# All routed tiles in layer one's program, shared experts' sums weighted at the end, twelve result slots

### What does this kernel compute?

```python
# conditioned mixture: one expert by type, two shared experts, a gate for each sequence
s0 = relu(x @ swi[0]) @ swo[0];  s1 = relu(x @ swi[1]) @ swo[1]
eo = relu(x @ wi[type]) @ wo[type]
gate_in = concat([eo[:, 0], s0[:, 0], s1[:, 0]])
w = softmax(relu(gate_in @ g1) @ g2)              # 3 weights for each of 128 sequences
c = eo * w[:, 0] + s0 * w[:, 1] + s1 * w[:, 2]
# attention (16 heads of 8) on layernorm(c), residual, layernorm, top 2 of 8 experts
c = c + attention(layernorm(c)) @ w_o + b_o
h = layernorm(c);  topv, topi = top_k(h @ gate_w + gate_b, 2)
out_e = relu(h @ W1[e] + b1[e]) @ W2[e] + b2[e]   # FF = 512
x = x + c + sum over the two chosen experts of softmax(topv) * out_e
```

### What does the change do?

- The shared experts' input is turned once, unweighted. Both experts use it. Each expert's second product is made with the hidden values as the stationary operand, so that the sum comes out token by token, and VectorE applies the gate's weight to it (`middle` for the first expert, `mix` for the second) together with the type expert, which GpSimd weights. `sums` and `turn_back` are gone.
- The gate, which ran ahead of the loop, runs in the loop's round before the first chunk.
- `deal` is cut into six pieces placed between VectorE's early tiles; the rows that clear each region's end are written by SyncE alone.
- The program `experts` is gone. Its 48 tiles run as tiles 24 to 71 of the `..._row` functions, odd ones on a second set of banks (`second_banks`). VectorE weights their bias, where GpSimd did.
- Results have twelve slots (`XR`) instead of three. The orders of work of all engines are rearranged around this; most of the diff is such reordering and is cut here.

```diff
-XR = 3
+XR = 12
...
-        experts(nc, sb, pb, sem, ident, expert_of_tile, row_of_tile, row_low, row_high, rows_dram, y_dram, biases, bT)
...
+        def second_banks(t):
+            return t >= AT and t % 2 == 1
+
+        def va(t):
+            return pgh[0] if second_banks(t) else pz[0]
...
+                    if t == AT:
+                        sp.wait_ge(dealt, 2)
+                        sp.wait_ge(tail_sent, 16 * E)
+                        for q in range(RB):
+                            sp.wait_ge(sent[q], 16 * 2 * SB * len(range(q, NB, RB)))
...
+                for e in range(E):
+                    clear_end(e)
+                for t in range(AT - 4, ET):
+                    load_row(t)
...
-                    pool.tensor_tensor(xb[:, m], x1t[:, tiles_of(i), :],
-                                       wtok[:, tiles_of(i), m + 1:m + 2].to_broadcast([P, SB, D]), ALU.mult).then_inc(xb_made, 1)
+                    pool.tensor_tensor(ew[:, i % 2], eo[:, i % 2], wtok[:, tiles_of(i), 0:1].to_broadcast([P, SB, D]), ALU.mult)\
+                        .then_inc(ew_made, 1)
...
-                def turn_back(i):
-                    pe.wait_ge(yT_made, i + 1)
-                    claim("turns")
-                    for u in range(SB):
-                        last = nc.tensor.transpose(pt_[:, u * D:(u + 1) * D], yT[:, u * P:(u + 1) * P], ident[:])
-                    last.then_inc(y_turned, 1)
-                    free["turns"] = (c_made, i + 1)
+                        free["y"] = (c_made, i + 1) if m else (mid_made, i + 1)
+                    for u in range(SB):
+                        last = nc.tensor.matmul(py[:, u * D:(u + 1) * D], hh[:, e % HR, u * P:(u + 1) * P], cwo[:, m * KF + k],
+                                                start=(k == 0 and u == 0), stop=(k == KF - 1 and u == SB - 1))
+                    last.then_inc(s_made, 1)
...
-                        after(pe, made, t)
+                        after(pe, made, t if t <= AT else t - 1)
...
-                second_row(23)
+                for t in range(AT, ET + 1):
+                    if t < ET:
+                        first_row(t)
+                    if t + 2 < ET:
+                        turn_row(t + 2)
+                    second_row(t - 1)
...
-                def sums(i):
-                    act.wait_ge(s_made, NH * i + NH)
-                    after(act, y_turned, i)
-                    act.activation(yT[:], py[:], ACT.Copy).then_inc(yT_made, 1)
...
+                def middle(i):
+                    if i == 0:
+                        dve.wait_ge(wtok_made, 1)
+                    dve.wait_ge(s_made, NH * i + KF)
+                    dve.wait_ge(ew_made, i + 1)
+                    after(dve, c_made, i)
+                    for u in range(SB):
+                        last = nc.vector.scalar_tensor_tensor(mid[:, u], py[:, u * D:(u + 1) * D], wtok[:, i * SB + u, 1:2],
+                                                              ew[:, i % 2, u], ALU.mult, ALU.add)
+                    last.then_inc(mid_made, 1)
...
-                        last = nc.vector.scalar_tensor_tensor(cres[:, i % 2, u], eo[:, i % 2, u], wtok[:, i * SB + u, 0:1],
-                                                              pt_[:, u * D:(u + 1) * D], ALU.mult, ALU.add)
+                        last = nc.vector.scalar_tensor_tensor(cres[:, i % 2, u], py[:, u * D:(u + 1) * D], wtok[:, i * SB + u, 2:3],
+                                                              mid[:, u], ALU.mult, ALU.add)
...
-                result_row(23)
-                deal()
+                for t in range(AT, ET + 1):
+                    if t < ET:
+                        hidden_row(t)
+                        weigh_row(t)
+                    result_row(t - 1)
```

More of the change, by code:

```diff
@@ L1406, in claim, with gate, share @@
                         pe.wait_ge(*free[bank])
[L1408 to L1416, removed]
+                def gate(i, n):
+                    if i != -1:
+                        return
+                    if n == 0:
+                        pe.wait_ge(e0_loaded, 16)
+                        nc.tensor.transpose(pe_[:, 0:B], eo[:, 0, 0, :], ident[:]).then_inc(g_summed, 1)
+                    elif n == 1:
+                        pe.wait_ge(gT_made, 1)
+                        for j in range(3):
+                            last = nc.tensor.matmul(pf[:, 0:B], g1[:, j, :], gT[:, j, :], start=(j == 0), stop=(j == 2))
+                        last.then_inc(g_first, 1)
+                    else:
+                        pe.wait_ge(gr_made, 1)
+                        nc.tensor.matmul(pgh[0][:, 0:3], gr[:], g2[:], start=True, stop=True).then_inc(g_second, 1)
+                def share(i):
+                    if i != 0:
+                        return
                     pe.wait_ge(gwts_made, 1)
@@ L1596, in second_row @@
                     for k in range(KF):
-                        last = nc.tensor.matmul(py[:, 0:D], vh[:, q, k * P:(k + 1) * P],
+                        last = nc.tensor.matmul(vo(t)[:, 0:D], vh[:, q, k * P:(k + 1) * P],
                                                 ew2[:, bass.ds(e * FF + k * D, D)], start=(k == 0), stop=(k == KF - 1))
                     last.then_inc(vy_summed, 1)
-                early()
-                pe.wait_ge(wtok_made, 1)
                 for i in range(FIRST, NB):
[L1604 to L1609, removed]
                     if ok(i - 2):
@@ L1613, in _ @@
                         first(i, 0, 3)
-                        turn_x(i, 1)
+                        first(i, 1, 0)
                     if ok(i - 2):
@@ L1617, in _ @@
                     if ok(i):
+                        second(i, 0, 0)
                         second(i, 0, 1)
-                        second(i, 0, 2)
                     if ok(i - 2):
                         scores(i - 2, 1)
-                    if ok(i):
-                        first(i, 1, 0)
                     if ok(i - 3):
@@ L1626, in _ @@
                     if ok(i):
+                        second(i, 0, 2)
+                    share(i)
+                    if ok(i):
                         first(i, 1, 1)
+                    if ok(i - 1):
+                        turn_normed(i - 1)
                     if ok(i - 3):
                         logits(i - 3)
-                    if ok(i - 1):
-                        turn_normed(i - 1)
                     if ok(i):
@@ L1637, in _ @@
                         turn_p(i - 2, 2)
+                    if ok(i):
+                        first(i, 1, 2)
+                    if ok(i - 2):
+                        turn_p(i - 2, 3)
                     if ok(i - 1):
                         keys(i - 1)
-                    if ok(i - 2):
-                        turn_p(i - 2, 3)
-                    if ok(i):
-                        first(i, 1, 2)
                     if ok(i - 3):
@@ L1647, in _ @@
                         attend(i - 2)
+                    if ok(i):
+                        second(i, 1, 0)
                     if ok(i - 1):
                         value_rows(i - 1)
-                    if ok(i):
-                        second(i, 1, 0)
                     if ok(i - 2):
                         turn_o(i - 2)
+                    if ok(i - 1):
+                        scores(i - 1, 0)
                     if ok(i):
@@ L1660, in _ @@
                     if ok(i):
+                        first(i, 1, 3)
+                    gate(i, 0)
+                    if ok(i):
                         second(i, 1, 2)
-                        first(i, 1, 3)
-                    if ok(i - 1):
-                        scores(i - 1, 0)
                     if ok(i + 1):
                         first(i + 1, 0, 0)
+                    gate(i, 1)
                     if ok(i):
                         second(i, 1, 3)
+                    gate(i, 2)
                     if ok(i + 1):
                         first(i + 1, 0, 1)
+                        first(i + 1, 0, 2)
+                turn_p(NB - 2, 0)
                 turn_row(0)
-                turn_back(NB - 1)
-                turn_p(NB - 2, 0)
                 turn_p(NB - 2, 1)
+                turn_row(1)
+                scores(NB - 2, 1)
                 first_row(0)
-                scores(NB - 2, 1)
                 turn_h(NB - 3)
-                turn_row(1)
-                second_row(0)
+                turn_row(2)
                 logits(NB - 3)
@@ L1787, in high, with gate @@
-                def high(i, m):
-                    n = NSH * i + m
-                    act.wait_ge(x_turned, n + 1)
-                    after(act, z_made, KF * (n - 1))
-                    act.activation(xh[:, n % 2], pt_[:], ACT.Copy).then_inc(xh_made, 1)
+                def gate(i, n):
+                    if i != -1:
+                        return
+                    if n == 0:
+                        act.wait_ge(g_summed, 1)
```

(120 more changed lines are left out.)

621 lines of the change are left out of this document (226 added, 395 removed).

### Where does the old version spend its time?

The page is one execution under the profiler, slowest core; times in us unless marked ns, Lnnn a source line. Parts: engine busy times, 40 slices in busy tenths (PEclk is TensorE's granted clock), DMA queues, the critical chain, the costliest instruction groups (busy, mean ns, idle before and its releaser), DMA issues. The chain is left out here.

```text
span 733.0 us, 18201 instructions
## 1 busy us (share of the span) xinstructions
PE 588.1 (80%) x5428; PEld 446.7 (61%) x5429; DVE 402.9 (55%) x1407; ACT 384.0 (52%) x792; POOL 333.1 (45%) x372
## 2 busy tenths in 40 slices
PE   1588988765999939999799998986886764999970
PEld 0233454434999925656566665664676654999960
DVE  6236899964333311347486686774554353566545
ACT  0234777664566413555546645663444433888840
POOL 1255677744000013433376675653335651777760
PEclk9998999866999967999999999998678895999995
DMA  9810001113422100104152112132011212222219
GB/s 281 276 31 1 26 33 44 37 45 116 136 67 68 37 4 15 38 21 145 29 170 56 53 43 55 36 81 63 27 36 38 65 44 57 75 73 69 75 41 341
DMA packets 72071, 54.03 MB, mean 74 GB/s; under 512 B 25816, under 2 KB 63520, under 8 KB 71600
## 3 DMA queue, kind: packets, MB, share of 16 engines
q1 hardware_dynamic: 60400, 34.36, 16.8%
q0 software_dynamic: 6432, 13.25, 5.6%
q10 hardware_dynamic: 5152, 5.34, 2.2%
HBM read 30.30 MB, written 22.62 MB: 72 GB/s over the span
## 5 line engine op out<-in xcount | busy, mean ns | idle before, releaser
L1309 POOL DMA_INDIRECT rows_dram<-u_row,u_slots x64 | 62.5, 976 | 45.9 <-DVE u_slots L2192 29.3
L1446 PE MATMUL u_py<-u_hh,cwo 128*128 128x512 f32 x128 | 65.8, 609 | 0.0
L2474 POOL DMA_INDIRECT y_dram<-x_y,x_to x48 | 48.1, 1003 | 27.5 <-DVE x_y L2580 26.4
L1797 ACT ACTIVATE u_hh<-u_pz 128x512 f32<-128x512 f32 x64 | 36.8, 596 | 40.7 <-PE u_pz L1438 40.1
L2510 PE MATMUL x_py<-w,x_h 128*128 x384 | 51.5, 278 | 0.3 <-issue 0.3
L2569 DVE TENSOR_SCALAR x_h<-x_pc,p_bT 128x128 f32<-128x128 f32 x96 | 29.4, 346 | 37.3 <-PE x_pc L2500 30.7
L2510 PEld LDWEIGHTS x_py<-w,x_h 128*128 128x128 f32 x384 | 47.4, 194 | 0.5 <-issue 0.5
L1319 POOL DMA_INDIRECT y_dram<-v_y,v_to x24 | 23.1, 962 | 40.8 <-DVE v_y L2283 34.3
L788 POOL DMA_INDIRECT xs_dram<-x,type_slot x32 | 31.6, 987 | 20.2 <-DVE x L702 12.3
L1263 POOL DMA_INDIRECT u_eo<-eo_dram,type_slot x1 | 1.0, 1027 | 84.9 <-issue 84.9
L953 PE MATMUL e_py<-cwt,e_h 128*128 x288 | 38.9, 279 | 0.7 <-issue 0.5
(11 more groups left out here) (370 smaller groups left out, 1662.2 us busy)
## 6 DMA issues: line engine op xcount, KB each, us to landing
w<-in_mw SPq DMA_DIRECT2D x2, 2048.0 KB
x_xs<-rows_dram SPq DMA_DIRECT2D x48, 65.0 KB
cwt<-in_cw SPq DMA_DIRECT2D x1, 2560.0 KB, 10.3
xs_dram<-zero SPq DMA_DIRECT2D x1, 2304.0 KB, 16.3
e_xs<-xs_dram SPq DMA_DIRECT2D x36, 64.0 KB
eo_dram<-e_y SPq DMA_DIRECT2D x36, 64.0 KB
x_dram<-x SPq DMA_DIRECT2D x8, 256.0 KB
x1t<-x_dram SPq DMA_DIRECT2D x8, 256.0 KB, 4.6
```

The costliest lines, as they stand in the source:

```text
L1309: pool.indirect_dma_start(rows_dram, bass.IndirectOffsetOnAxis(ap=slots[:, q, k, u:u + 1], axis=0), row[:, q, k, u, :], None).then_inc(sen ...
L1446: nc.tensor.matmul(py[:], cwo[:, m * KF + k], hh[:, e % HR], start=(m == 0 and k == 0), stop=(m == NSH - 1 and k == KF - 1)).then_inc(s_ma ...
L1797: act.activation(hh[:, e % HR], pz[e % 2][:], ACT.Relu).then_inc(hh_made, 1)
L2474: pool.indirect_dma_start(y_dram, bass.IndirectOffsetOnAxis(ap=to[t % R][:], axis=0), y[:, t % R, :], None).then_inc(sent[t % R], 16)
```

### How fast was the old version?

| | before |
|---|---|
| median of 3 runs | 738.13 us (733.78 to 745.29) |
| the profiled execution: its time, its span | 734.74 us, 733.0 us |
| mean granted TensorE clock | 0.907 of full speed |
| TensorE busy | 588.1 us (80% of the span) |
| VectorE, ScalarE, GpSimd busy | 402.9, 384.0, 333.1 us |

### What did the forecast say?

The prediction took TensorE's own work to bound the chunk loop and late tiles, with idleness at the boundary between early and late tiles. 735 - 9 (start) - 10 (loop) - 13 (boundary) + 3 (dealing) gave about 706 us, 8 in 10 between 691 and 722.

### What happened to the run time?

Change in run time: +1.2%.

The changed kernel takes 745.45 us (median of 12 runs, 740.47 to 751.95) against 737.41 us (12 runs, 731.92 to 745.29) before: a ratio of 1.0117 [1.0074, 1.0161]. It is 1.2% slower, where 706 us was forecast. The profiled execution took 745.47 us, with a span of 743.8 us.

A forecast was written before the change was run, and what follows sets the result against it.

The forecast's parts named there:

- The start: Before the first shared matmul: turning the input unweighted, with the gate beside it, saves 9 of 10 us.
- The chunk loop: Layer one, 296 to 500 us, bounded by TensorE's work: fewer input transpositions and turns back save 10 us.
- The second products: Shared experts' second matmuls: the column count stays, so their cost was taken as equal.
- The boundary between early and late tiles: 602 to 620 us: dealing among early tiles and loads issued ahead save 13 us; six dealing pieces cost about 3.
- The late tiles: 620 to 710 us: still TensorE-bound, VectorE has room for bias weighting (0.28 us a tile), twelve result slots cost nothing.
- The other side: Strongest counter-case: interleaved engines wait at 500 to 602 us, late tiles take 2.3 instead of 1.88 us; 20 us each, 746 us.

### Why was the prediction wrong?

The main cause, outright: the change reorders GpSimd's round in the chunk loop, so that its indirect scatter DMAs (they write rows to places that a table names) run at the same time as TensorE's bursts of 64 short matmuls for the attention scores, and TensorE then stands still for microseconds. The chunk loop, from the first to the last chunk's conditioned sum, took 212.8 us instead of 188.2, +24.6 us, and this outweighs all that the change saves. An undisturbed burst takes 1.15 us; nine of the changed loop's 13 took 2.3 to 4.3 us, each beside indirect DMAs, and the time from a burst's start to VectorE's step behind it grew by 20.5 us in sum. With two waits added to the changed kernel that hold the scatters until the scores are done, the loop took 191.2 us and the kernel 724.83 us, 0.9746 [0.9644, 0.9848] of the kernel before. With one GpSimd step of the kernel before moved so that its scatters meet the bursts, the loop took 216.3 us and the kernel 1.0222 [1.0118, 1.0326] of its time. The cause was taken away in the one kernel and put into the other.

Point by point:

- *The start: 10.1 us between the gate's transposition and the first shared matmul, 9 us of which go because the input is turned before it is weighted.* Right: the first shared matmul came at 267.6 instead of 276.6 us, -9.0 us.
- *The chunk loop: TensorE is busy 189.57 us of 204 at a clock of 0.99, so its own work bounds the stage, and eight input transpositions and eight turns back fewer shorten it by 10 us.* This step failed, and it failed in its premise. The busy share was read as "more or less work on TensorE is more or less time". It held only as long as few indirect DMAs fell into the bursts. The forecast looked at how much work each engine loses and not at which instructions of other engines the new order puts beside TensorE's; the moved GpSimd steps were in the full diff, and a burst of 3.4 us beside three gathers, which are indirect DMAs as well, was in the profile before. What happened in place of -10 us was +24.6 us: VectorE waited 51.7 us for scores instead of 10.3.
- *The second products keep their columns and cost the same in four pieces.* Right as far as whole times resolve it: in the kernel with the scatters apart, one 512-column matmul in place of four of 128 gave 724.36 us against 725.73, inside the spread of either. TensorE's recorded time for these products in the loop is not equal, though: 57.0 us before, 63.2 with the scatters apart, 60.2 with the scatters apart in the wide form.
- *The boundary between early and late tiles: 13 us of idleness go, and 3 us come back for dealing in VectorE's order.* Near: the way from the last chunk's slots to the first late tile fell from 48.3 to 40.7 us, -7.6 against -10. The idle stretch at 602 to 620 us is filled, but a standstill lies just ahead of it. Twelve indirect DMAs run in a row from 584.1 to 598.2 us, TensorE pauses 9.77 us up to 602.37, and ScalarE and VectorE wait with it. Alternating eight of these DMAs with the tiles' own result DMAs gained nothing (ratio to the kernel before 1.0105 [1.0048, 1.0161]). That the DMAs cause this standstill too is not shown, and what would avoid it was not found.
- *The late tiles stay bound by TensorE, and twelve result slots cost nothing.* Right: from 620 to 710 us TensorE is busy 88.31 us of 90, and the way from the first late tile to the end took 119.4 us instead of 117.6.
- *The other side, named with 746 us: in-order engines wait on each other from 500 to 602 us, and the late tiles slow down to 2.3 us.* The time was met (745.45), but by coincidence: neither the place nor the mechanism was. From the last chunk's sum to its slots, 484 to 567 us before and 501 to 584 after, the kernel took 82.9 and 82.7 us, and the late tiles kept their pace.

The end of the changed kernel's standstill in the tail, from its timeline:

```profile
601.25 0.63 ACT L1916 ACTIVATE v_h<-u_pz,p_bT 128x128 f32<-128x128 f32 x2 [13.68 <-remote]
601.36 0.61 DVE L2349 TENSOR_SCALAR v_h<-u_pz,p_bT 128x128 f32<-128x128 f32 x2 [4.28 <-remote]
...
602.37 0.44 PE L1605 MATMUL u_pe<-ident,v_x 128*128 128x128 f32 x1 [9.77 <-ACT v_xT L1899]
```

Three engines go on within 1.2 us, two of them released by something that the profile can't name ("remote").

What stays open. With the scatters held the loop takes 191.2 us (196.4 in a second run), not the 178 that 10 us less than 188.2 would be. (That it is longer than 188.2 is not shown: the two traces of this one kernel lie 5 us apart.) So the saving in transpositions did not show even then. By its records TensorE had as much to do as before, 175.45 us instead of 175.97: the transpositions of the input and back fell from 12.1 to 3.6 us, and the second products rose by 6.2. The granted clock in that loop is 0.96 instead of 0.99, worth about 5 us if all of TensorE's 175 us scaled with it (an estimate from the two rows). Three bursts there still took 4.2, 2.3 and 2.1 us, each beside GpSimd's gathers, and VectorE's one wait of 5.4 us for a "remote" release stands behind the longest of them; holding the gathers back as well was not tried. TensorE also waits for VectorE's rows and choices of experts there (3.4 and 2.6 us). No run separates these.

Nor is it settled what couples the indirect DMAs to TensorE: the runs moved the scatters in time, and did not change their size, number or target. Gathers and scatters both go with stretched bursts, so it is not writing alone. Nor is it, in one burst at least, the loading of instructions: while a burst ran from 409.62 to 413.69 us in the kernel before with its step moved, the trace has no packet on either of its two instruction queues (the nearest start at 401.4 and 417.5 us).

### What carries over to other kernels?

Before counting what a stage saves, look in the timeline at what runs beside its short, closely packed instructions, compare the same burst at several places (here 1.15 us at most places and 3.4 us at one, before anything was changed), and ask of each moved step on another engine what it will run beside afterwards. Here moving one group of four DMA issues in each round cost 2.2% of the kernel, more than the transpositions were to save. When all engines do less in the same stretch and the busy engine's gaps are put down to "issue" or "remote", don't look for the cause in its own work: look for what the other queues do in that moment. Such a cause is tested cheaply by putting it into the kernel before and taking it out of the kernel after, by reordering one step or adding a wait or two.

### What did the runs show of the hardware?

- A burst of 64 short matmuls (32x32 weights, 128 columns) took 1.15 us undisturbed. Beside GpSimd's indirect DMAs, issued about 1.3 us apart, every one took longer, 1.5 to 4.3 us in the loops of the kernels before and after and of their two variants with the scatters moved, with gaps, most of 0.3 us and one of 1.0, for which no wait is recorded. It was so beside scatters and beside gathers. That the indirect DMAs of one engine can hold up another engine's matmuls had not been expected.
- The end of a matmul in the profile is no proof that its result is there. Undisturbed, the waiting VectorE instruction started 0.06 us after the burst's recorded end (397.27 to 397.33); beside the scatters it started 2.6 us after (396.42 to 399.00). The Trainium skill says in "Perfetto Trace Analysis", section "Tensor Engine Instruction (MATMUL, LD_WEIGHTS)", that TensorE's end times are estimated and not observed; these two numbers agree. So the length of a standstill is read from who waits for TensorE.
- The clock fell behind the standstills. In the changed loop the granted clock went from 1.00 to 0.50, the lower of its two levels (1.2 and 2.4 GHz), seven times, each time 2 to 5 us after the start of a stretched burst; behind the burst that began at 393.00 us it was 1.00 until 396.9 and 0.50 then. The 2335 matmul records of the loop before ran at a mean granted clock of 0.99, and at 0.91 once its scatters met the bursts (195.38 us of busy time instead of 175.97; one trace of each). Part of what the stalls cost is therefore paid as slower matmuls behind them.
